# A Mamba layer on one core: units with one TensorE and one VectorE drive, a third fill bank, and five convolution tiles tapped by ScalarE and GpSimd

### Which function is being tuned?

```python
ada = silu(c) @ ada_w.T + ada_b
shift, scale, gate = split(ada, 3, axis=1)
xn = layernorm(x, ln_g, ln_b) * (1 + scale[:, None]) + shift[:, None]
x_in, z = split(xn @ in_proj_w.T, 2, axis=-1)        # 1024 channels each
u = silu(causal_conv4(x_in, conv_w) + conv_b)        # 4 taps along the tokens, by channel
dt_r, B, C = split(u @ x_proj_w.T, [64, 80], axis=-1)
dt = softplus(dt_r @ dt_proj_w.T + dt_proj_b)
def step(h, inp):                                    # along the 128 tokens, h is [b, 1024, 16]
    dt_t, B_t, C_t, u_t = inp
    h = h * exp(dt_t[:, :, None] * A) + (dt_t * u_t)[:, :, None] * B_t[:, None, :]
    return h, einsum('bdn,bn->bd', h, C_t)
y = (scan(step) + u * D_param) * silu(z)
out = x + gate[:, None] * (y @ out_proj_w.T)
```

### What does the change do?

A unit now has four states and the sequences j and j + 2. The drives of sequence j come from TensorE into one bank (`drive[:, j]`, two such banks), those of sequence j + 2 from VectorE into `drive_v`, one bank; both are made for every unit, and a unit's scan is two scans of 512. Decays come two tiles in each step instead of four in every other step. The fills go round three banks, and their order and places in the steps are laid anew. For five of the eight convolution tiles ScalarE makes all four taps, three of them into scratch in SBUF, and GpSimd adds those. `gate_y` moves to steps 0 and 2 of 16. Some small transposes are split, the diagonals are made at other steps, and waits follow.

```diff
-    BD_AT = (END["bturn", 0] + 2, 60, 62, 63)
+    BD_AT = (END["bturn", 1] + 2, 60, 1, 5)
+    POOL_E = (0, 1, 2, 3, 4)
+    DVE_E = (5, 6, 7)
...
+        taps = [gate_bc[:, 0], gate_bc[:, 1], x_res[:, 0]]
...
-        drive = ps("drive", [P, 2, 2, 4, T])
+        drive = ps("drive", [P, 2, 4, T])
+        drive_v = ps("drive_v", [P, 4, T])
         y = ps("y", [P, 2, SEQS, P])
-        bank = ps("bank", [P, 2, TOK])
+        bank = ps("bank", [P, BANKS, TOK])
...
             def multiply_drive(g, i):
...
-                wait(pe, s_scan, upto(UNITS, g, i - 1))
-                for b in range(2):
-                    mm = pe.matmul(drive[:, 0, b].rearrange("p n t -> p (n t)"), vt[:, kq % 2, kb, b],
-                                   bd[:, nq, b].rearrange("p n t -> p (n t)"), start=True, stop=True)
-                mm.then_inc(s_drv, 1)
+                wait(pe, s_scan, upto(2 * UNITS, g, 2 * i - 3))
+                pe.matmul(flat(drive[:, j]), vt[:, kq % 2, kb, j], flat(bd[:, nq, j]), start=True, stop=True) \
+                    .then_inc(s_drv, 1)
...
-                    if h % 2 == 0 and not (last and h == UNITS - 2):
+                    if not (last and h >= UNITS - 2):
                         multiply_drive(g, h + 2)
...
+            def all_taps(g, e, first):
+                b, used, n = fill_no(g, ("conv", e))
+                if e == 0 and first:
+                    act.wait_ge(s_gate_st, 16)
+                elif e == 0:
+                    wait(act, s_oadd, upto(SEQS, g))
+                    wait(act, s_out[0], upto(32, g))
+                else:
+                    wait(act, s_cadd, upto(3 * len(POOL_E), g, 3 * e))
+                wait(act, s_filled, n + 1)
+                for j in range(3):
+                    nc.scalar.activation(taps[j], bank[:, b], ACT.Copy, scale=conv_k[:, e, DC - 2 - j:DC - 1 - j])
+                nc.scalar.activation(u[1 - g[1]][:, e], bank[:, b], ACT.Identity, scale=conv_k[:, e, DC - 1:DC],
+                                     bias=conv_c[:, e:e + 1]).then_inc(s_free[b], 1)
...
             def make_drive(g, i):
...
-                wait(dve, s_scan, upto(UNITS, g, i - 1))
-                dve.tensor_tensor(drive[:, 1],
-                                  seq(v[:, k % 4])[:, 2:4].unsqueeze(2).broadcast_to([P, 2, 4, T]),
-                                  b_bc[:, s % 2].rearrange("p n b t -> p b n t"), ALU.mult).then_inc(s_tt, 1)
+                wait(dve, s_scan, upto(2 * UNITS, g, 2 * i))
+                dve.tensor_tensor(drive_v[:], v[:, k % 4, (2 + j) * T:(3 + j) * T].unsqueeze(1).broadcast_to([P, 4, T]),
+                                  b_bc[:, s % 2, :, j], ALU.mult).then_inc(s_tt, 1)
...
-                    if h % 2 == 0:
-                        make_drive(g, h + 1)
-                    scan(g, h)
+                    make_drive(g, h)
+                    scan(g, h, 0)
+                    scan(g, h, 1)
                     for gd, e in due(g, h, first, last, "conv", 2):
-                        for j in range(3):
+                        for j in range(3 if e in DVE_E else 0):
                             tap(gd, e, j)
...
-                    if h == 1 and not first:
-                        gate_y(before(g), K - 1)
-                    if h % 16 == 15:
-                        gate_y(g, h // 16 * 2)
-                    if h % 16 == 1 and h > 1:
-                        gate_y(g, h // 16 * 2 - 1)
+                    if h % 16 in (0, 2):
+                        k = h // 16 * 2 - 2 + h % 16 // 2
+                        if h >= 16:
+                            gate_y(g, k)
+                        elif not first:
+                            gate_y(before(g), k + K)
...
+            def add_taps(g, e, js):
+                b, used, _ = fill_no(g, ("conv", e))
+                for j in js:
+                    if j == 0:
+                        wait(pool, s_free[b], used + 1)
+                    else:
+                        wait(pool, s_cadd, upto(3 * len(POOL_E), g, 3 * e + j))
+                    acc = seq(u[1 - g[1]][:, e])[:, :, j + 1:T]
+                    nc.gpsimd.tensor_tensor(acc, acc, seq(taps[j])[:, :, 0:T - 1 - j], ALU.add).then_inc(s_cadd, 1)
```

More of the change, by code:

```diff
@@ L108, in due, with emptied @@
                     yield before(g), f[1]
+    ACT_AT, slot = {}, 0
+    for f in FILLS:
+        if f[0] != "out":
+            slot = max(slot, END[f] + (2 if f[0] in ("gt", "gtp") else 1))
+            ACT_AT[f] = slot
+    assert slot < UNITS
+    def emptied(g, h, first, last):
+        return [f for f in FILLS if ACT_AT.get(f) == h and not left_out(f, first, last)]
     def before(g):
@@ L228, in mamba_program @@
         s_filled = sem("bank_filled")
-        s_free = [sem("bank0_free"), sem("bank1_free")]
+        s_free = [sem(f"bank{b}_free") for b in range(BANKS)]
         s_tap = sem("first_tap_made")
         s_conv = sem("conv_taps")
+        s_cadd = sem("conv_taps_added")
         s_u = sem("u_made")
@@ L386, in group @@
                                     load_gate(sp, gb, b + 2)
-                            if h == END["out", b] + 6 and b < 2:
+                            if h == END["out", b] + 7 and b < 2:
                                 load_residual(sp, gb, b + 2)
@@ L421, in _ @@
                     load_residual(sp, g, b + 2)
-            sp.wait_ge(s_out, 16 * SEQS * GROUPS)
+            for stored in s_out:
+                sp.wait_ge(stored, 32 * GROUPS)
         @block.tensor
@@ L498, in turn_v @@
             def turn_v(g, what):
-                kind, kq = what
-                ga = after(g) if kind == "vtn" else g
+                kind, n = what
+                ks = (n,) if kind == "vtn" else (2 * n, 2 * n + 1)
                 o = take_bank(g, what)
-                wait(pe, s_v, upto(K, ga, 2 * kq + 2))
-                for kb in range(2):
+                wait(pe, s_v, upto(K, after(g) if kind == "vtn" else g, ks[-1] + 1))
+                for k in ks:
                     for b in range(2):
-                        at = (2 * kb + b) * P
-                        mm = pe.transpose(o[:, at:at + P], v[:, (2 * kq + kb) % 4, b * T:(b + 1) * T], ident[:])
+                        at = (2 * (k - ks[0]) + b) * P
+                        mm = pe.transpose(o[:, at:at + P], v[:, k % 4, b * T:(b + 1) * T], ident[:])
                 mm.then_inc(s_filled, 1)
@@ L542, in multiply_drive @@
             def multiply_drive(g, i):
[L544 to L549, removed]
-                    wait(pe, s_bd, upto(NQ, g, nq + 1))
-                wait(pe, s_scan, upto(UNITS, g, i - 1))
-                for b in range(2):
-                    mm = pe.matmul(drive[:, 0, b].rearrange("p n t -> p (n t)"), vt[:, kq % 2, kb, b],
-                                   bd[:, nq, b].rearrange("p n t -> p (n t)"), start=True, stop=True)
-                mm.then_inc(s_drv, 1)
+                if i >= UNITS:
+                    g, i = after(g), i - UNITS
+                kq, nq, kb, j, k = parts(i)
+                if nq == 0 and j == 0 and (kb == 0 or kq == 0):
+                    wait_read(pe, *((g, ("vt", kq)) if kq else (before(g), ("vtn", kb))))
+                if kq == 0 and kb == 0 and j == 0:
+                    wait(pe, s_bd, upto(NQ, g, nq + 1))
+                wait(pe, s_scan, upto(2 * UNITS, g, 2 * i - 3))
+                pe.matmul(flat(drive[:, j]), vt[:, kq % 2, kb, j], flat(bd[:, nq, j]), start=True, stop=True) \
+                    .then_inc(s_drv, 1)
             def add_states(g, i):
@@ L559, in add_states @@
                     g, i = before(g), i + UNITS
-                kq, nq, kb, bp, k = parts(i)
-                if nq == 0 and bp == 0:
+                kq, nq, kb, j, k = parts(i)
+                if nq == 0 and j == 0:
                     wait(pe, s_y, upto(K, g, k - 1))
@@ L570, in add_states @@
                     for n in range(4):
-                        end = nq == NQ - 1 and bp == 1 and b == 1 and n == 3
-                        mm = pe.matmul(y[:, kb, 2 * bp + b], hbuf[:, i % HRING, b, n], ident[:],
+                        end = nq == NQ - 1 and j == 1 and b == 1 and n == 3
+                        mm = pe.matmul(y[:, kb, 2 * b + j], hbuf[:, i % HRING, b, n], ident[:],
                                        start=False, stop=end, is_transpose=True)
@@ L596, in _ @@
             x_proj(g, range(KH, K))
-            turn_b(g)
+            turn_b(g, 0)
+            turn_b(g, 1)
             dt_tile(g, ("dtn", 0))
@@ L708, in first_tap @@
                                      bias=conv_c[:, e:e + 1]).then_inc(s_tap, 1)
+            def all_taps(g, e, first):
[12 more added lines that the diff above has]
+                                     bias=conv_c[:, e:e + 1]).then_inc(s_free[b], 1)
             def silu_u(g, half):
-                for e in (KH * half + KH - 2, KH * half + KH - 1):
-                    b, used, n = fill_no(g, ("conv", e))
+                if number(g) == -1 or half:
```

(106 more changed lines are left out.)

91 lines of the change are left out of this document (49 added, 42 removed).

### What does the profiler show before the change?

How to read it: one execution, slowest core, us unless ns; L and a number is a source line. 1 busy time by engine, 2 the same in 40 slices (tenths; PEclk the granted TensorE clock), 3 DMA queues, 4 the chain that set the end, 5 groups by cost and what they waited for, 6 DMA issues and landing times.

```text
span 9071.6 us, 96942 instructions
## 1 busy us (share of the span) xinstructions
PE 7635.5 (84%) x30928; PEld 4378.3 (48%) x30928; DVE 7249.7 (80%) x4759; ACT 4522.4 (50%) x7173; POOL 6272.8 (69%) x3082
## 2 busy tenths in 40 slices
PE   7888888888888888888888888888888888888888
PEld 4444444444444444444454444444444544445444
DVE  6888887788877888878888788877788877888887
ACT  4545545455454455555545445554455454554553
POOL 4676776667766677666677666776667766677667
PEclk9999999999999999999999999999999999999999
DMA  3333333333333333333333333333333333333333
GB/s 129 107 107 123 129 132 111 111 124 123 130 115 107 123 124 133 115 113 120 121 128 120 113 119 118 134 122 118 107 121 130 132 111 112 124 123 129 115 113 114
DMA packets 493252, 1088.89 MB, mean 120 GB/s; under 512 B 30017, under 2 KB 293185, under 8 KB 427138
## 3 DMA queue, kind: packets, MB, share of 16 engines
q1 hardware_dynamic: 492674, 1081.95, 34.4%
HBM read 1045.93 MB, written 35.91 MB: 119 GB/s over the span
## 4 chain that ended last, share of the span: by engine, by line
POOL 46%; issue 41%; PE 8%; DVE 3%; ACT 1%; POOLq 1%; DMA 0%; SPq 0%; DVEq 0%; ACTq 0%
POOL hbuf L1010 38%; POOL v L1018 3%; POOL x_res L1058 2%; PE drive L553 2%; POOL bd L1027 2%; PE y L572 2%; DVE hbuf L899 1%; PE bank L530 1%; PE bank L453 1%; POOL newton L1049 1%; PE bank L469 1%; POOLq L146 1%; DVE u_mem L863 1%; DVE drive L886 0%; ACT dec L653 0%
## 5 line engine op out<-in xcount | busy, mean ns | idle before, releaser
L1010 POOL TENSOR_TENSOR hbuf<-hbuf,c_bc 128x1024 f32<-128x1024 f32 x2048 | 5291.4, 2596 | 2641.3 <-DVE hbuf L899 2626.0
L899 DVE TENSOR_TENSOR_SCAN hbuf<-dec,drive 128x1024 f32<-128x1024 f32 x2048 | 4590.7, 2270 | 563.4 <-PE drive L553 497.8
L653 ACT ACTIVATE dec<-dt,a_neg 128x508 f32<-128x508 f32 x4096 | 2645.1, 710 | 1183.1 <-DVE hbuf L899 1170.1
L572 PEld LDWEIGHTS y<-ident,hbuf 128*128 128x128 f32 x16384 | 1961.0, 145 | 1017.7 <-issue 832.6
L553 PE MATMUL drive<-bd,vt 128*128 128x512 f32 x4096 | 2134.9, 647 | 195.6 <-DVE hbuf L899 194.9
L572 PE MATMUL y<-ident,hbuf 128*128 128x128 f32 x16384 | 2187.2, 278 | 60.7 <-POOL hbuf L1010 60.7
L886 DVE TENSOR_TENSOR drive<-v,b_bc 128x1024 f32<-128x1024 f32 x1024 | 1703.4, 1664 | 59.6 <-issue 33.5
L453 PE MATMUL bank<-xnt,w_conv 128*128 128x512 f32 x2048 | 1100.1, 660 | 565.4 <-DVE u_mem L863 458.8
L553 PEld LDWEIGHTS drive<-bd,vt 128*128 128x128 f32 x4096 | 838.0, 209 | 1307.0 <-issue 948.3
L469 PE MATMUL bank<-wzo,xnt 128*128 128x512 f32 x2048 | 1029.2, 611 | 204.5 <-DVE dt L876 204.3
L530 PE MATMUL bank<-wzo,u_mem 128*128 128x512 f32 x2048 | 1008.4, 612 | 144.9 <-ACT xnt L699 74.8
(11 more groups left out here) (73 smaller groups left out, 3782.9 us busy)
## 6 DMA issues: line engine op xcount, KB each, us to landing
c_bc<-bc_dram SPq DMA_DIRECT2D x512, 1024.0 KB, 4.8
b_bc<-bc_dram SPq DMA_DIRECT2D x512, 512.0 KB, 3.8
wzo<-in_in_proj_wt SPq DMA_DIRECT2D x62, 1024.0 KB, 6.6
wzo<-in_out_proj_wt SPq DMA_DIRECT2D x62, 1024.0 KB, 5.3
xs<-in_x SPq DMA_DIRECT2D x64, 512.0 KB, 4.6
gate_bc<-gate_rows_dram SPq DMA_DIRECT2D x128, 256.0 KB, 5.2
x_res<-in_x SPq DMA_DIRECT2D x128, 256.0 KB, 4.2
out<-x_res SPq DMA_DIRECT2D x128, 256.0 KB, 2.0
```

The costliest lines, as they stand in the source:

```text
L572: mm = pe.matmul(y[:, kb, 2 * bp + b], hbuf[:, i % HRING, b, n], ident[:], start=False, stop=end, is_transpose=True)
L653: nc.scalar.activation(dec[:, c % 2, :, n, 1:T], seq(dt[:, k % 4])[:, :, 1:T], ACT.Exp, scale=a_neg[:, k, 4 * nq + n:4 * nq + n + 1]).then ...
L899: dve.tensor_tensor_scan(o, flat(dec[:, c % 2, 2 * bp:2 * bp + 2]), flat(drive[:, bp]), 0.0, ALU.mult, ALU.add).then_inc(s_scan, 1)
L1010: nc.gpsimd.tensor_tensor(hbuf[:, i % HRING], hbuf[:, i % HRING], c_bc[:, s % 2, :, 2 * bp:2 * bp + 2].rearrange("p n b t -> p b n t"), AL ...
```

### How long did it take before?

| | before |
|---|---|
| measured time, median of 3 | 9074.52 us |
| the profiled execution's time | 9073.45 us |
| its span | 9071.6 us |
| its mean granted TensorE clock | 0.935 |
| TensorE (PE) busy | 7635.5 us, 84% |
| VectorE (DVE) busy | 7249.7 us, 80% |
| ScalarE (ACT) busy | 4522.4 us, 50% |
| GpSimd (POOL) busy | 6272.8 us, 69% |

### Faster or slower?

Change in run time: +3.1%.

The changed kernel takes 9360.51 us (median of 4 runs, 9358.77 to 9362.25) against 9073.74 us before (4 runs): 1.0314 times as long, 95% interval 1.0296 to 1.0332. It is 287 us slower, where 524 us less were forecast.

What follows compares the result with a forecast made beforehand. No engine was full, so the prediction counted busy time and waits of VectorE, which carries the recurrence: busy time net nothing, waits -550, -350 and -170 us gave 8,005 us; half the saving gave 8,550 us, range 8,200 to 8,980.

Steps and rivals of the forecast that it cites:

- The busy time would stay level: VectorE's busy time: cutting products and scans adds 338 us, 465 tap instructions leaving saves 344 us, net nothing.
- The waits would fall by up to 1,070 us: VectorE's waits: gate_y about -550 us, the scan's for TensorE's drive about -350, taps and third fill bank -170.
- gate_y's part: VectorE's gate_y, waiting 605.2 us for TensorE's sums, comes a unit later, so nearly all should go, about -550 us.
- The wait for TensorE's drive: VectorE's scan waits 497.8 us; a drive bank per unit, asked for two units ahead, saves about 350 us.
- Half of the saving was taken: Whole kernel: full saving gives 8,005 us; half taken because GpSimd, 650 us busier, may slow VectorE's product, giving 8,550 us.
- The strongest way to a slower kernel: ScalarE waits for GpSimd's additions, delaying decays: 155 tiles at 5 us, 775 us, kernel 9,250 us; slower by over 0.2%: 0.13.
- five eighths of the taps' 298.0 us of waiting: VectorE's tap waits, gone where taps leave; with the third fill bank loosening TensorE's waits, -170 us.
- the cut of a product: VectorE's 1,024-element drive product at 1.23 us becomes two at 0.67 us, so each cut costs 0.11 us.

### Why was the prediction wrong?

The main cause of the 287 us is that VectorE's drive product (dt u times B, both inputs in SBUF) was cut in two and so met a running GpSimd instruction about four times as often: 1,221 products of 2,048 were held up, against 289 of 1,024 before. A product that starts while GpSimd works waits for its end: 2.89 us instead of 0.70 us where GpSimd was 0.02 us ahead. The time above the shortest product went from 473 us to 1,899 us. With the second input taken from PSUM instead, all instructions and sizes kept (the product is then not the true drive), the changed kernel took 8,109 us instead of 9,361 us, and the same edit took only 134 us off the kernel before. Cutting the product in two in the kernel before, with nothing else, cost 311 us.

- **The busy time would stay level.** This is the step that failed. The forecast set 338 us for cutting products and scans against 344 us for taps taken away, net nothing. For undisturbed instructions that came out: with the second input in PSUM in both kernels VectorE was busy 6790.7 us before the change and 6671.7 us after it, 119 us less. But the mean product of the kernel before took 1664 ns against 1.23 us undisturbed, and the forecast left these 0.43 us out of the price of the cut, as if two halves would lose together what one whole had lost. What is lost goes with the instruction: the wait is for what is left of GpSimd's 2.36 us, and a product of 512 elements waits for it like one of 1,024. So VectorE's busy time rose by 1,299 us: 1,426 us more of time above the shortest product, less the 120 us or so that the rest gave back. Doubling the 473 us would have given 946 us; it became 1,899.
- **The waits would fall by up to 1,070 us.** VectorE's idle time did fall by 1,010 us, in part by luck, for a VectorE that is held up waits less for others: the halved product alone took 530 us off the idle time of the kernel before. With no product blocked the idle time is 2,150 us before the change and 1,447 us after it, 703 us less with the moved taps. gate_y's part was right in its mechanism: its wait for TensorE's sums went from 605.2 to 3.9 us, and is 3.9 us with no product blocked too. The wait for TensorE's drive went from 497.8 us to nothing that shows, but with no product blocked it is 205.7 us. With the PSUM input in both, the two kernels stand at 8,943 and 8,109 us; the 834 us between them are for the rest of the change as a whole, moved taps included, and no run parts the banks from the new order. Some of it may be that the added wait for TensorE's drive costs the kernel before more (1,136.4 us of waiting).
- **Half of the saving was taken, for a GpSimd that may slow the product more.** The right suspicion without a price: some 530 us were set aside, and the product's time above its shortest grew by 1,426 us. A price could have been had from the trace before, where the product's shortest, median and longest are 1202, 1307 and 3450 ns: most are hardly slowed and some wait over 2 us.
- **The strongest way to a slower kernel: ScalarE, in order, waits for GpSimd's additions, the decays come late, 775 us.** A real cause, and the second one, but mis-sized. With the taps back on VectorE the changed kernel took 9,109 us, so the move cost 251 us, 1.6 us for each of 155 tiles where 5 us had been set. With no product blocked the move cost some 384 us (8,109 against 7,726 us). VectorE's wait for decays was 372.7 us with the moved taps and 3.3 us without. The 9,250 us that the forecast gave for this case need a gain of 600 us elsewhere, which it called small.

Two smaller slips of the sum cost little: five eighths of the taps' 298.0 us of waiting are 186 us and so more than the 170 us set for them and the third bank together, and the cut of a product costs 0.18 us (0.70 twice against 1.22 us) and not 0.11.

The two causes together: with the PSUM input in both kernels and the taps left on VectorE, the change takes the kernel from 8,943 to 7,726 us.

Why the blocked share rose from 289 of 1,024 products to 1,221 of 2,048, and not only their number, the traces show in part. In the changed kernel 477 products begin up to 0.1 us behind the start of a GpSimd instruction, and 557 begin with GpSimd idle and less than 0.05 us ahead of its next start: half of all products are that close a race, most of them right behind the scan whose end releases GpSimd too. The 477 that lost it make 999 of the 1,899 us above the shortest product. In the kernel before these were 12 and 177 of 1,024, and with the halves alone, where scans stayed whole, 182 and 227 of 2,048, with 861 products blocked and 1,184 us above the shortest. That another place for the product would end it is not shown: no run moved it.

### What carries over to other kernels?

Price a VectorE instruction by its operands and its count: with two SBUF inputs beside a busy GpSimd, each one draws the chance of waiting out a whole GpSimd instruction, so cutting one in two can double that cost or more (473 us became 1,184 us and 1,899 us here), while an input in PSUM removed it. Behind a mean, look for the spread: a shortest of 1.2 us and a longest of 3.45 us is the sign of some that wait and not of all being slow. And before work goes to an engine with spare time, see what that engine issues behind it in order: half-idle ScalarE made VectorE wait 372.7 us, because copies that waited for GpSimd stood ahead of the decays.

### What did the runs show of the hardware?

- A blocked product of two SBUF inputs ends a fixed time after the GpSimd instruction: 0.56 us for 512 elements, 1.09 us for 1,024. Both are 0.11 to 0.14 us less than the whole product (0.69 and 1.20 to 1.23 us), so that much of it passes while it waits.
- The block goes both ways and is decided by a lead of hundredths of a microsecond: GpSimd 0.02 us ahead cost VectorE 2.2 us, VectorE 0.15 us ahead cost GpSimd 0.38 us. With GpSimd's instruction at 2.36 us and the product at 0.70 us, losing is far dearer for VectorE.
- With one input in PSUM the product did not contend: of 2,048, 1,425 began with over 0.6 us of a GpSimd instruction left, and none took more than 698 ns.
- A scan with decays in SBUF and drives in PSUM was never held up: the changed kernel's 2,048 first scans took 1205 to 1222 ns and its 2,048 second ones 1185 to 1198 ns, beside a GpSimd that is busy 73% of the span.
